# The order in which the four sequences of chunk 0 are finished and screened

## What was changed

The order of the last step of chunk 0 becomes a constant, 1, 2, 3, 0 in place of 0, 1, 2, 3. The products of B and the screenings of chunk 0 go in it; the `late` products of the fourth sequence go ahead of its product of B, as before. The waits on `h_ready` and `screened` that name a sequence of chunk 0 get that sequence's place in the new order, and the first half of the squares' sums of chunk 0 follows the screening that is now last.

```diff
+FIRST_ORDER = (1, 2, 3, 0)
-SUMS = {(0, 3): (0, 0), (1, 0): (0, 1), (1, 2): (1, 0)}
+SUMS = {(0, FIRST_ORDER[-1]): (0, 0), (1, 0): (0, 1), (1, 2): (1, 0)}
...
             first_corr(KT - 1)
-            for j in range(last_seq):
+            for j in FIRST_ORDER:
+                if j == last_seq:
+
+                    pe.wait_ge(first_xa_lo_made, 1)
+                    for k in range(KT):
+                        w_times_x(0, last_seq, k, [late])
                 b_times_xa(0, j)
-
-            pe.wait_ge(first_xa_lo_made, 1)
-            for k in range(KT):
-                w_times_x(0, last_seq, k, [late])
-            b_times_xa(0, last_seq)
...
                     if c in LATE_AX and j == 0:
 
-                        pe.wait_ge(screened, PER_CHUNK)
+                        pe.wait_ge(screened, FIRST_ORDER.index(last_seq) + 1)
                         a_times_x(c)
...
-            act.wait_ge(h_ready, 1)
+            act.wait_ge(h_ready, FIRST_ORDER.index(0) + 1)
             act.wait_ge(a_16_ready, 1)
             nc.scalar.activation(h_own[:, 0, :], h_ps[0][:, :], ACT.Copy).then_inc(part_saved, 1)
...
-                    dve.wait_ge(h_ready, n + 1)
+                    dve.wait_ge(h_ready, n + 1 if c else FIRST_ORDER.index(j) + 1)
...
-                for j in range(PER_CHUNK):
+                for j in range(PER_CHUNK) if c else FIRST_ORDER:
                     screen(c, j)
```

## The program it belongs to

```
H     = einsum('btd,od->bto', x, W)                 # x 32 x 128 x 1024, W 1024 x 1024, f32
xa    = einsum('btd,brd->btr', x, A[adapter_idx])   # 8 adapters of rank 16
delta = einsum('btr,bor->bto', xa, Bm[adapter_idx]) * scalings[adapter_idx]
h     = H + delta
x_scale = max|h| / (448*0.8);  w_scale = max(max|h|, max|weight|) / (448*0.8)
out   = x + einsum('bsd,od->bso', fp8(h / x_scale) * x_scale, fp8(weight / w_scale) * w_scale) + bias
```

## Baseline

| what | value |
|---|---|
| time, median of 3 runs | 221.85 us (220.84 to 222.88) |
| profiled execution: time / span of its slowest core | 221.1 us / 219.3 us |
| PE (TensorE) busy | 202.5 us, 92% |
| DVE (VectorE), ACT (ScalarE), POOL (GpSimd) busy | 66%, 50%, 29% |
| one screening (DVE, L1181), 29 of them | 1220 ns mean |
| chain of work that ended last, by engine | PE 78%, DMA 9%, DVE 7%, SPq 3%, ACT 1% |
| PE idle before L601, released by DVE tok_max L1181 | 0.3 us |

### Its profile

How to read it: one execution, slowest core, us unless ns; L and a number is a source line. 1 busy time by engine, 2 the same in 40 slices (tenths; PEclk the granted TensorE clock), 3 DMA queues, 4 the chain that set the end, 5 groups by cost and what they waited for, 6 DMA issues and landing times.

```text
span 219.3 us, 2656 instructions; the slowest of 8 cores (217.7 to 219.3 us)
## 1 busy us (share of the span) xinstructions
PE 202.5 (92%) x992; PEld 120.5 (55%) x992; DVE 145.4 (66%) x223; ACT 110.0 (50%) x114; POOL 64.5 (29%) x43
## 2 busy tenths in 40 slices
PE   0399969999999999999999999999999999999991
PEld 0278857644444444444444444469777888875450
DVE  0285656636984593597592874998996346599881
ACT  2366375567299568496484618722410141098610
POOL 0299994022543262362361015030001001010000
PEclk9999999999999999999999999999999999999998
DMA  4999998408999999139148039940000201560064
GB/s 64 340 315 328 314 350 239 179 0 238 310 297 305 330 317 270 58 98 297 38 143 264 24 109 237 209 114 28 3 0 0 97 0 18 188 96 1 3 237 156
DMA packets 11265, 36.25 MB, mean 165 GB/s; under 512 B 1392, under 2 KB 1904, under 8 KB 11248
## 3 DMA queue, kind: packets, MB, share of 16 engines
q1 hardware_dynamic: 9360, 30.19, 42.8%
q0 software_dynamic: 1600, 5.31, 10.7%
q10 hardware_dynamic: 288, 0.52, 1.2%
HBM read 33.66 MB, written 2.36 MB: 164 GB/s over the span
## 4 chain that ended last, share of the span: by engine, by line
PE 78%; DMA 9%; DVE 7%; SPq 3%; ACT 1%; issue 1%
PE h_ps L601 38%; DMA a_land<-in_A 9%; PE h_ps L603 7%; PE h_ps L765 7%; PE side L580 5%; PE h_ps L907 5%; SPq L387 2%; DVE weight_q L1444 2%; PE side L585 2%; PE h_ps L846 2%; PE h_ps L620 1%; DVE q L1436 1%; DVE tok_max L1181 1%; DVE h_own L1434 1%; SPq L383 1%; PE h_ps L642 1%
## 5 line engine op out<-in xcount | busy, mean ns | idle before, releaser
L601 PE MATMUL h_ps<-w,x 128*128 128x512 f16 x384 | 86.8, 379 | 0.3 <-DVE tok_max L1181 0.3
L601 PEld LDWEIGHTS h_ps<-w,x 128*128 128x128 f16 x384 | 37.0, 98 | 45.7 <-issue 1.1
L1181 DVE TENSOR_REDUCE tok_max<-h_ps 128x1 f32<-128x1024 f32 x29 | 34.8, 1220 | 23.7 <-PE h_ps L620 19.7
L603 PE MATMUL h_ps<-w_hi,x_hi 128*128 128x512 f32 x112 | 29.6, 409 | 9.5 <-ACT w_hi L970 9.3
L951 ACT ACTIVATE sq<-x 128x2048 bf16<-128x2048 f16 x12 | 22.9, 1906 | 23.8 <-DVE sq_sum L1187 23.8
L603 PEld LDWEIGHTS h_ps<-w_hi,x_hi 128*128 128x128 f32 x112 | 21.5, 195 | 14.8 <-DVE x_hi L1252 9.2
L474 POOL TENSOR_SCALAR w<-w_land 128x1024 f16<-128x1024 f32 x8 | 23.1, 2908 | 8.7 <-DMA w_land<-in_W 8.7
L943 ACT ACTIVATE x<-x_land 128x1024 f16<-128x1024 f32 x24 | 24.0, 1047 | 3.1 <-DMA x_land<-in_x_t 3.0
L496 POOL DMA_INDIRECT b_packed<-b_rows,packed_rows x10 | 10.2, 1025 | 46.6 <-PE h_ps L620 40.2
L1186 DVE TENSOR_TENSOR sq<-sq 128x1024 bf16<-128x1024 bf16 x16 | 17.5, 1092 | 5.3 <-ACT sq L951 5.3
L506 POOL TENSOR_TENSOR w_sq_sum<-w_sq_sum,w_sq 128x1152 bf16<-128x1152 bf16 x7 | 16.7, 2379 | 2.9 <-ACT w_sq L957 2.8
(11 more groups left out here) (204 smaller groups left out, 256.1 us busy)
## 6 DMA issues: line engine op xcount, KB each, us to landing
x_land<-in_x_t SPq DMA_DIRECT2D x31, 512.0 KB, 6.5
weight_f<-in_weight SPq DMA_DIRECT2D x8, 512.0 KB, 15.6
w_land<-in_W SPq DMA_DIRECT2D x7, 512.0 KB, 13.2
res<-in_bias SPq DMA_DIRECT2D x4, 512.0 KB, 5.3
res<-in_x_rows POOLq DMA_DIRECT2D x4, 512.0 KB, 8.1
out<-res SPq DMA_DIRECT2D x7, 256.0 KB, 2.5
a_land<-in_A SPq DMA_DIRECT2D x1, 512.0 KB, 18.9
b_land<-in_B SPq DMA_DIRECT2D x1, 512.0 KB, 19.5
```

Of the source, the lines that this page charges most:

```text
L601: nc.tensor.matmul(ps[:, hs], x_16[:, c % 2, k, tok(j)], w_16[:, k, hs], start=k == 0, stop=False)
L603: nc.tensor.matmul(ps[:, hs], x_hi[:, k, tok(j)], w_hi[:, k, hs], start=k == 0, stop=False)
L1181: nc.vector.tensor_reduce(tok_max[:, n:n + 1], h, AX.X, ALU.max, apply_absolute_value=True).then_inc(screened, 1)
```

## On the chip

Run time went down by 0.59%.

The changed kernel takes 219.9 us in the median of 20 runs, and the kernel before 221.14 us in 20. The ratio is 0.9941, 95% interval 0.9927 to 0.9955: faster by 1.3 us, with 1.0 to 1.6 us in the interval. The profiled execution of the changed kernel took 219.49 us, its slowest core (core 2) 217.7 us.

A forecast was written before the change was run, and what follows sets the result against it. TensorE was taken to set the time where the change acts. Gaps of 0.13 and 0.47 us go, 0.60 us together; 221.85 - 0.6 gives 221.25 us, predicted as 221.2 us, range 220.4 to 222.1.

The forecast's parts named there:

- That what is saved at the end of chunk 0 reaches the end: TensorE sets the time nearly throughout from chunk 1 to the scale search, so the 0.60 us saved should reach the end.
- The wait of chunk 1 for the second screening: TensorE at the start of chunk 1: could start at 42.16, starts at 42.63 us; the 0.47 us gap goes.
- The wait for b_lo at the first product of B: TensorE after chunk 0's last correction product: could start at 37.36, starts at 37.49 us; the 0.13 us gap goes.
- the rival: Ahead of the stretch: product of A starts at 27.9 instead of 28.7 us, giving the gain beyond 0.74 us; no chance given.
- The side chain through the copy, the squares and B in half precision: First sequence's chain slips 0.4 us, ends about 50.4, needed at 50.7 us; slack shrinks from 1.3 to some 0.3 us.
- the way to a loss that was named: That side chain slips 1.5 us instead of 0.4; TensorE waits 0.8 us at chunk 1's first product of B: 222.1 us.
- The base of the sum: Time of the kernel before from which the 0.6 us gain was subtracted: 221.85 us, giving 221.25 us.

## Afterwards

### Why the prediction was right in its direction and wrong in its size

The main cause of the gain: TensorE no longer waits at the end of chunk 0, neither for `b_lo` (the low part of B, made by a subtraction of VectorE) nor for the second screening. The stretch from the start of its last correction product to the start of chunk 1 fell from 5.50 us, or 6.33 us on cores where `b_lo` was slowed by GpSimd, to 4.77 us on all cores (4.76 to 4.79). In 20 runs each the kernel went from 221.14 to 219.9 us, ratio 0.9941 (0.9927 to 0.9955). It was forecast to gain 0.60 us, with 221.2 us as its time and a range down to 220.4 us.

**That what is saved at the end of chunk 0 reaches the end: right.** On the slowest core chunks 1 to 6 take 101.37 us in both traces, and the rest 75.30 and 75.27 us.

**The wait of chunk 1 for the second screening, forecast at 0.47 us: right.** With VectorE's screening order changed and nothing else, the stretch fell from 5.50 to 5.02 us, and the mean span (the mean over the 8 cores and the runs) by 0.44 us. The time of the slowest core did not resolve it (ratio 0.9992, 0.9968 to 1.0015).

**The wait for b_lo at the first product of B, sized at 0.13 us: this is the step that failed.** The product could have started at 37.36 and started at 37.49. That was read on one core, the slowest, which had a short `b_lo` of 1.22 us. Two of the eight cores of the same execution had one of 2.06 us, and their first product of B started 1.20 us behind the last correction product: with products that follow each other every 0.23 us, a gap of 0.97 us. Over the five kernels in which GpSimd's cast was not held back, `b_lo` was long on 21 of 40 profiled cores. Even the short case was sized too small. On undisturbed cores the stretch was 5.02 us with the screening wait removed and this wait kept, and 4.77 us with both removed: 0.25 us. The wait itself is 0.13 us of it; another 0.08 us is that the product behind it is followed only 0.31 us later (37.49 to 37.80), and the next ones go 0.23 to 0.24 us apart.

The three terms are 0.48 us for the screening, 0.25 us for the undisturbed wait and 0.83 × 21 / 40 = 0.44 us for the slow `b_lo`. They sum to 1.17 us, and the mean span fell by 218.29 - 217.12 = 1.17 us. That the two agree to the last digit is luck: each mean span has a standard error of 0.05 us or so, and the share of 21 in 40 is pooled over five kernels. In the one profiled execution of the kernel before it was 2 in 8, with which the sum would be 0.94 us.

**That GpSimd's cast is what makes b_lo late is shown.** With GpSimd's last cast of W (its conversion to half precision) held until `b_lo` was made, `b_lo` took 1.22 us on all 24 profiled cores of three kernels. The kernel before gained 0.59 us in its mean span by that alone. The changed kernel gained nothing from it (217.12 us with and without): the new order had already hidden it. And with the wait for `b_lo` put back into the changed kernel the gain in the mean span fell from 1.17 to 0.42 us. That also refutes the rival, by which the change gained in the loads ahead of chunk 0: it would have kept 1.1 us. The product of A starts anywhere from 26.5 to 31.8 us over all the cores profiled, whatever the kernel.

The Trainium skill, "SBUF — State Buffer", section "Who interferes with whom", has a rule that bears on it: "A DVE instruction with two SBUF inputs contends with a GpSimd instruction that reads SBUF". The traces agree on who is hit: `b_lo` and `w_lo` (the same subtraction for the last slice of W), with two SBUF inputs, take 0.84 and 0.87 us more beside the cast. Two screenings, whose one input lies in PSUM, took 2.36 us together beside a cast from 36.36 to 39.13 us, and 2.35 us with no cast beside them. Core 0 of the changed kernel with the cast held back:

```profile
36.36 2.77 POOL L477 TENSOR_SCALAR w<-w_land 128x1024 f16<-128x1024 f32 x1 [2.00 <-DVE b_lo L1235]
36.86 2.36 DVE L1184 TENSOR_REDUCE tok_max<-h_ps 128x1 f32<-128x1024 f32 x2 [0.66 <-PE h_ps L668]
```

**The side chain through the copy, the squares and B in half precision, forecast to keep 0.3 us of slack: right.** It ended 0.36 us ahead of its use, so the way to a loss that was named, a slip by which TensorE would wait 0.8 us for it, did not come about.

**The base of the sum.** The forecast started from 221.85 us, the median of three runs; 20 runs gave 221.14 us. Of the 1.3 us between 221.2 and 219.9 us about 0.7 us is this. The other 0.6 us is that the measured gain was 1.24 us and not 0.60; it is put down to the mis-sized wait, whose part in the mean span is 0.25 + 0.44 us where 0.13 us was forecast. In later runs the kernel before had medians of 220.96 and 220.91 us, against which the gain is 1.0 to 1.1 us.

What stays open: how much each part is worth in the time of the slowest core, which is the metric. Without the contention the kernel before had a ratio of 0.9995 (0.9974 to 1.0017), while its mean span fell by 0.59 us. A hint lies in the traces of the five kernels in which the cast was not held. Of their 40 cores the five whose product of A started latest (29.3 us or later) all had a short `b_lo`, and three of them were the slowest of their execution. Whether this holds in most executions was not tried.

### What to carry to other kernels

Before a wait is sized, read the same two instructions on all cores: here the slowest core showed 0.13 us, and two of the eight 0.97 us. Put first the work that needs none of the late operands: in the new order the stretch was 4.76 to 4.79 us, whether `b_lo` took 1.22 or 2.06 us. Where the metric is the slowest of 8 cores with scattered loads, the mean span of the cores told differences of 0.4 us that the ratio of the times did not.

### What the runs showed of the hardware that was not expected

A subtraction of VectorE (128x1024, two SBUF inputs, f32) and a cast of GpSimd (128x1024, f32 to f16) delay each other, and the order of their starts decides who waits. With `w_lo` started 0.07 to 0.08 us ahead of the cast, `w_lo` kept its 1.22 us, the cast took 3.76 to 3.78 us instead of 2.77, and the next subtraction, `b_lo`, took 2.06 us. With the cast 0.03 us ahead it kept its 2.77 us and `w_lo` took 2.09 us (core 2 of the changed kernel):

```profile
33.27 2.77 POOL L475 TENSOR_SCALAR w<-w_land 128x1024 f16<-128x1024 f32 x1
33.30 2.09 DVE L1205 TENSOR_TENSOR w_lo<-w_land,w_hi 128x1024 fp32r<-128x1024 f32 x1
```

But the loser did not wait for the whole of the other's instruction: `b_lo` was held for 0.84 us, while the cast went on 0.65 us past its end. The times say how long each shuts the other out, if a delayed instruction is taken to run its undisturbed 1.22 or 2.77 us once it goes on. On all 21 cores with a long `b_lo` the cast had started 0.07 to 0.85 us behind `w_lo` and went on 1.07 to 1.09 us after the start of `w_lo`, and `b_lo` went on 0.89 or 0.90 us after that. The same 0.90 or 0.91 us lay between the cast and a held `w_lo` on the three cores where the cast came first. A subtraction that started later in a cast was not held: not at 1.91 us (core 1 of the kernel before), and not at 1.10 us. The last was in the kernel before with the products of `b_lo` last, core 0, where a small subtraction that started 0.37 us into the cast took 0.81 us (0.29 us on other cores) and `w_lo` behind it kept its short time:

```profile
32.46 2.77 POOL L474 TENSOR_SCALAR w<-w_land 128x1024 f16<-128x1024 f32 x1
32.83 0.81 DVE L1160 TENSOR_TENSOR first_xa_lo<-first_xa,xa_hi 128x128 fp32r<-128x128 f32 x1
33.56 1.21 DVE L1205 TENSOR_TENSOR w_lo<-w_land,w_hi 128x1024 fp32r<-128x1024 f32 x1
```

So in these traces only the first 0.9 us of the 2.77 us cast kept a subtraction out. Why the rest did not is not shown.

The Trainium skill, "SBUF — State Buffer", section "Who interferes with whom", says that "Issue order, not op shape, decides who blocks", and the traces agree while the first of the two still shuts the other out: 0.9 us for the cast, and 1.1 us of its 1.22 us for `w_lo`. The same page, section "SBUF: two separate sides", says of this pair too that whichever starts first holds the shared ports for its whole instruction and the other fully blocks. For these subtractions the measured delay was 0.83 to 0.88 us beside a cast of 2.77 us, and the measurement decides.
